# A causal-attention macaron layer on eight cores: set-up with casting loads, the inverse in two steps, and the exponential in two halves in long tiles

## What was changed

The c_attn and c_proj slabs are loaded by GpSimd's queue, which casts to bf16 in the transfer, straight into 32 places in buffers that are unused until later (lnT3, PT, y_sb and parts of q_sb, sq_sb, k_sb and v_sb). The c_attn loads start when the sixth feed-forward slab is there; the first xT load waits for the third. The casts on VectorE and ScalarE are gone, and so are the waits of the x loads for them. A fold takes two slabs and one copy of two banks, on ScalarE. Folds 0 to 7 stand behind the eight F1 units of the first tile, folds 8 to 11 between its query/key units. The c_proj folds (CF) and the constant row (CE) become units of the dense fill in step 1. The inverse is split: the logarithm stays at the end of a group of heads, its exponential (rinv) and the multiply that uses it stand one chunk later each. In the third and fourth tile of a sequence the four scores of a chunk are two pairs, SA and SB, next to each other, each with an exponential of its own over two banks; SA of a chunk waits for the first half of the exponential before, SB for the second. The V units of later tiles stand in other places.

```diff
@@ _ahead
     if n == 0:
         o += [("T2", 2), ("ap2", 3), ("T2", 3)]
         for m in range(8):
-            o += [("fold", m), ("QK", m)] + ([("R", m - 1)] if m > 0 else [])
+            o += [("QK", m)] + ([("fold", 8 + (m - 1) // 2)] if m % 2 else []) + ([("R", m - 1)] if m > 0 else [])
             o += [("NQ",)] if m == 5 else []
-        o += [("fold", 8), ("R", 7), ("fold", 9), ("NK",), ("fold", 10), ("MB",), ("fold", 11)]
-        o += [("V", j) for j in range(4)] + [("fold", f) for f in range(12, 16)] + [("ceff",)]
+        o += [("V", 0), ("R", 7), ("V", 1), ("NK",), ("V", 2), ("MB",), ("V", 3)]
+        for m, k in enumerate([k for k in o if k[0] == "F1"]):
+            o.insert(o.index(k) + 1, ("fold", m))
     else:
-        o += [("V", 0), ("T2", 2), ("ap2", 3), ("T2", 3)]
+        o += [("V", 0), ("T2", 2), ("ap2", 3), ("V", 1), ("T2", 3)]
...
+def _project():
+    return [("CF", 0, g, h) for g in range(4) for h in range(2)] + [("CE", 0, 0), ("CE", 0, 1)]
...
@@ _plan
+    if s == (1 if nt >= 3 else 0):
+        behind = _project()
...
-    o = [("S", s, 0)]
+    scores = ("SA", "SB") if t >= nt // 2 else ("S",)
+    o = [(k, s, 0) for k in scores]
...
         if c + 1 < 4 * n:
-            o.append(("S", s, c + 1))
+            o += [(k, s, c + 1) for k in scores]
         if c == 0 and s > 0:
+            o.append(("rinv", s - 1, 3))
+        if c == (1 if nt >= 3 else 0) and s > 0:
             o.append(("ymul", s - 1, 3))
         if c > 0:
             o.append(("PV", s, c - 1))
             if c % n == 0:
                 o.append(("end", s, c // n - 1))
             if c % n == 1 and c > n:
+                o.append(("rinv", s, c // n - 1))
+            if c % n == 2 and c > n:
                 o.append(("ymul", s, c // n - 1))
@@ pool_prog
+        def load_slab(k):
+            src = d_wattn[128 * k:128 * k + 128, :] if k < 24 else d_cpT[128 * (k - 24):128 * (k - 24) + 128, :]
+            pool.dma_start(out=slab(k), in_=src).then_inc(
+                *K.up("w_in%d" % (k // 2) if k < 24 else "cp_in", ("slab", k // 2), 16))
+
+        K.wait_ge(pool, "pool", "me_in2", 0)
         load_xT(0)
+        K.wait_ge(pool, "pool", "me_in5", 0)
+        for k in range(24):
+            load_slab(k)
         for k in plan:
             if k[0] in ("st1", "st2", "st3"):
                 rstd(*k)
+            elif k == ("fold", 0, 8):
+                for i in range(24, 32):
+                    load_slab(i)
@@ pe_prog
+        def exp_of(what, n, i):
+            half = what == "SA" and ("SA", n, i) in step_of
+            return "act_done", ("expA" if half else "exp", n, i)
...
-                K.wait_ge(pe, "pe", "act_done", ("exp",) + CHUNKS[e - 1])
-            for r in range(4):
+                K.wait_ge(pe, "pe", *exp_of(what, *CHUNKS[e - 1]))
+            for r in range(*parts_of(what)):          # SA: 0, 1; SB: 2, 3; S: all four
...
         def fold(f):
+            bk = 2 + 2 * (f % 2)
+            K.wait_ge(pe, "pe", "w_in%d" % f, ("slab", f))
...
             for k in (2 * f, 2 * f + 1):
-                K.wait_ge(pe, "pe", caster(k)[1], ("cast", k))
...
+                for c in range(8):
+                    mm = pe.matmul(PS[:, 512 * (bk + k % 2) + 64 * c:512 * (bk + k % 2) + 64 * c + 64],
+                                   slab(k)[:, 128 * c:128 * c + 128], bd_q if k < 8 else bd_kv, start=True, stop=True)
@@ act_prog
-            act.activation(PT4[:, e % 3, :, off:], PS3[:, 0:4, off:], AF.Exp, bias=bexp[:, b:b + 1]).then_inc(
-                *K.up("act_done", ("exp", n, i)))
+            lo, hi = parts_of(what)
+            act.activation(PT4[:, e % 3, lo:hi, off:], PS3[:, lo:hi, off:], AF.Exp, bias=bexp[:, b:b + 1]).then_inc(
+                *K.up("act_done", ("expA" if what == "SA" else "exp", n, i)))
```

More of the change, by code:

```diff
@@ L80 @@
          "cpb_in", "rope_in", "xt_in"]
-        + ["me_in%d" % i for i in range(8)]
+        + ["me_in%d" % i for i in range(8)] + ["w_in%d" % i for i in range(12)] + ["cp_in"]
         + ["xin%d" % i for i in range(NX)] + ["out%d" % i for i in range(NX)])
@@ L112, in _ahead @@
     elif n + 1 < ns:
-        for j, before in enumerate([("QK", n, 2), ("QK", n, 4), ("QK", n, 6), ("V", n, 1)]):
+        for j, before in enumerate([("QK", n, 2), ("QK", n, 4), ("QK", n, 6), ("V", n, 2)]):
             o.insert(o.index(before), ("st1", n + 1, j))
@@ L200, in _plan @@
     if s == ns:
-        return held + [("ymul", s - 1, 3)] + fill
+        return held + [("rinv", s - 1, 3), ("ymul", s - 1, 3)] + fill
     t = s % nt
@@ L331, in _lay_down, with slab @@
     PT4 = PT.ap().rearrange("p (b r t) -> p b r t", b=3, r=4)
-    disha = y_sb.bitcast(F32)
+    disha = lnT2.bitcast(F32)
     PS3 = PS.ap().rearrange("p (b w) -> p b w", b=8)
     PSB4 = PSB.ap().rearrange("p (b d w) -> p b d w", b=8, d=8)
-    wb = PT
+    cpb = lnT3.bitcast(F32)
+    def slab(k):
+        if k < 2:
+            return lnT3[:, 1024 * k:1024 * k + 1024]
+        if k < 6:
+            return PT[:, 1024 * (k - 2):1024 * (k - 2) + 1024]
+        if k < 12:
+            return y_sb[:, 1024 * (k - 6):1024 * (k - 6) + 1024]
+        if k < 14:
+            return q_sb[:, 2048 + 1024 * (k - 12):2048 + 1024 * (k - 12) + 1024]
+        if k < 16:
+            return sq_sb[:, 1024 * (k - 14):1024 * (k - 14) + 1024]
+        if k < 24:
+            kv, i = (k_sb, k - 16) if k < 20 else (v_sb, k - 20)
+            return kv[:, 2048 + 1024 * i:2048 + 1024 * i + 1024]
+        kv, i = (k_sb, k - 24) if k < 28 else (v_sb, k - 28)
+        return kv[:, 3 * 2048 + 1024 * i:3 * 2048 + 1024 * i + 1024]
     def bank(i, hi=512):
@@ L363, in _lay_down @@
     step_of = {k: s for s in range(-1, NS + 1) for k in _plan(s, bpc, seq)}
+    last_s = {k[1]: k for k in plan if k[0] in ("S", "SA", "SB")}
     def copier(what, n):
@@ L373, in emptied @@
         return "act_done" if k[0] == "R" else "dve_done", ("ev",) + k
-    UNITS = [k for k in plan if k[0] in ("F1", "T2", "CP", "T3", "QK", "R", "NQ", "NK", "MB", "V", "F2")]
+    UNITS = [k for k in plan if k[0] in ("F1", "T2", "CP", "T3", "QK", "R", "NQ", "NK", "MB", "V", "F2", "CF", "CE")]
     unit_no = {k: i for i, k in enumerate(UNITS)}
@@ L379, in dense @@
         return 6 + unit_no[k] % 2
[L381 to L391, removed]
     def sync_prog(sy):
@@ L406, in load_rope @@
                 sy.dma_start(out=dst[:], in_=src[:, T * t:T * t + T]).then_inc(*K.up("rope_in", n, 16))
[L408 to L416, removed]
         sy.dma_start(out=disha[:, 0:1024], in_=d_disha2).then_inc(*K.up("disha_in", 0, 16))
@@ L430, in sync_prog @@
         load_x(3)
[L431 to L436, removed]
         for i in range(4, min(NXA, NSUB)):
-            K.wait_ge(sy, "sync", caster(last[i])[1], ("cast", last[i]))
+            K.wait_ge(sy, "sync", "dve_done", ("me", i - 3))
             load_x(i)
+        K.wait_ge(sy, "sync", "pe_done", ("fold", 0))
+        sy.dma_start(out=cpb[0:1, 0:1024], in_=d_cpb).then_inc(*K.up("cpb_in", 0, 16))
         def keep_x1(i):
@@ L580, in qk @@
             if n == 0:
-                K.wait_ge(pe, "pe", "act_done", ("fold", 2 * m))
-                K.wait_ge(pe, "pe", "dve_done", ("fold", 2 * m + 1))
+                K.wait_ge(pe, "pe", "act_done", ("fold", m))
             for d in ds:
@@ L613, in value @@
             if n == 0:
-                K.wait_ge(pe, "pe", "act_done", ("fold", 22))
-                K.wait_ge(pe, "pe", "dve_done", ("fold", 23))
+                K.wait_ge(pe, "pe", "act_done", ("fold", 11))
             for d in ds:
@@ L641, in f2, with scores @@
                 mm.then_inc(*K.up("pe_done", ("F2", n, j, h)))
-        def scores(n, i):
+        def scores(what, n, i):
             t = n % NT
@@ L689, in fold @@
         def fold(f):
-            for k in (2 * f, 2 * f + 1):
-                K.wait_ge(pe, "pe", caster(k)[1], ("cast", k))
[L693 to L720, removed]
@@ L722, in const_row @@
-        def const_row():
-            for g in range(4):
[L725 to L730, removed]
+            bk = 2 + 2 * (f % 2)
@@ new lines, in fold @@
+            K.wait_ge(pe, "pe", "w_in%d" % f, ("slab", f))
+            if f >= 2:
+                K.wait_ge(pe, "pe", "act_done", ("fold", f - 2))
+            else:
+                K.wait_ge(pe, "pe", "dve_done", "biases")
+            for k in (2 * f, 2 * f + 1):
+                for c in range(8):
+                    mm = pe.matmul(PS[:, 512 * (bk + k % 2) + 64 * c:512 * (bk + k % 2) + 64 * c + 64],
+                                   slab(k)[:, 128 * c:128 * c + 128], bd_q if k < 8 else bd_kv, start=True, stop=True)
@@ new lines, in fold, with fold_cp @@
+            mm.then_inc(*K.up("pe_done", ("fold", f)))
+        def fold_cp(n, g, h):
+            bk = start_unit(("CF", n, g, h))
+            K.wait_ge(pe, "pe", "cp_in", ("slab", 15))
+            for o in range(2):
+                mm = pe.matmul(PS[64 * o:64 * o + 64, 512 * bk:512 * bk + 512], bd_l2o,
```

(112 more changed lines are left out.)

30 lines of the change are left out of this document (15 added, 15 removed).

## The computation

```python
def ffn(x, weight, disha):            # result + pooled @ disha
    result = einsum('bsd,od->bso', x, weight)
    pooled = x.reshape(*x.shape[:-1], 16, 64).sum(axis=-2)
    return result + pooled @ disha

def attn(x):                          # 16 heads of 64, latent 32 per head
    q, k, v = heads(split(x @ c_attn_w.T + c_attn_b))
    q, k, v = q @ q2l_w.T + q2l_b, k @ kv2l_w.T + kv2l_b, v @ kv2l_w.T + kv2l_b
    q, k = rope(q), rope(k)
    att = softmax(causal((q @ wqk_w.T + wqk_b) @ k.T * 32 ** -0.5))
    y = (att @ v) @ l2o_w.T + l2o_b
    return merge(y) @ cproj_w.T + cproj_b

x = x + 0.5 * ffn(layernorm(x))       # x: (32, 2048, 1024) f32
x = x + attn(layernorm(x))
x = x + 0.5 * ffn(layernorm(x))
```

## The kernel as it stood

| | |
|---|---|
| time, median of 3 | 2180.42 us (2180.06 to 2182.19) |
| the profiled execution | 2183.53 us |
| its span on the slowest core | 2182.0 us (all cores: 2170.2 to 2182.0) |
| TensorE busy | 1785.3 us (82%) |
| ScalarE busy | 1315.3 us (60%) |
| VectorE busy | 1169.1 us (54%) |
| GpSimd busy | 332.0 us (15%) |
| TensorE busy in 100 to 140 us | 25.26 of 40 us, granted clock 0.71 |
| TensorE busy in 400 to 600 us | 176.91 of 200 us, granted clock 0.99 |
| ScalarE idle before the exponential (L1045) | 612.7 us, 591.1 of it until the scores (L654) |
| TensorE idle before the scores (L654) | 152.2 us, 151.1 of it until the exponential |

### Its profile

One profiled execution on the slowest core, in us unless ns is written; L12 is line 12 of the kernel. 1 busy time (PEld: TensorE's weight loads), 2 busy tenths in 40 slices (PEclk: granted clock), 3 DMA queues, 4 the chain that ended last, 5 costly groups with the idle time before them and its releaser, 6 DMA issues.

```text
span 2182.0 us, 36746 instructions; the slowest of 8 cores (2170.2 to 2182.0 us)
## 1 busy us (share of the span) xinstructions
PE 1785.3 (82%) x13578; PEld 621.0 (28%) x13578; DVE 1169.1 (54%) x2038; ACT 1315.3 (60%) x985; POOL 332.0 (15%) x582
## 2 busy tenths in 40 slices
PE   3666878888887888888887888888887878888777
PEld 0222222323233232323233233332323223222222
DVE  5446555645546565646456654645555655643334
ACT  1233576767764466766774556676775456676772
POOL 0111221211112121111111221121111211010000
PEclk9778999999999899999999999999999989998999
DMA  7447121214123132313214122312314031111211
GB/s 227 129 156 222 35 68 54 69 64 126 49 76 95 54 87 78 93 54 107 78 54 116 54 78 83 97 54 76 110 44 126 35 78 61 42 40 40 78 39 68
DMA packets 65025, 179.62 MB, mean 82 GB/s; under 512 B 5970, under 2 KB 26706, under 8 KB 64852
## 3 DMA queue, kind: packets, MB, share of 16 engines
q1 hardware_dynamic: 47956, 160.50, 21.2%
q0 software_dynamic: 16896, 16.78, 5.1%
HBM read 126.92 MB, written 67.11 MB: 89 GB/s over the span
## 4 chain that ended last, share of the span: by engine, by line
PE 55%; ACT 18%; DVE 13%; issue 10%; DMA 2%; POOL 1%; SPq 0%; DVEq 0%; ACTq 0%; POOLq 0%
ACT PT L1045 16%; PE PS L584 9%; PE PS L654 8%; PE PS L637 8%; PE PS L561 8%; PE PS L680 5%; PE PS L628 5%; PE PS L617 4%; PE PS L685 3%; DVE bn L821 3%; DVE w_sb L877 2%; DVE ln_sb L839 2%; PE PS L626 1%; PE PS L573 1%; DMA x_sb<-ffnT 1%
## 5 line engine op out<-in xcount | busy, mean ns | idle before, releaser
L1045 ACT ACTIVATE PT<-PS,bexp 128x2048 bf16<-128x2048 f32 (+3 forms) x640 | 1094.3, 1710 | 612.7 <-PE PS L654 591.1
L654 PE MATMUL PS<-q_sb,k_sb 32*128 32x512 bf16 (+3 forms) x2560 | 239.2, 361 | 152.2 <-ACT PT L1045 151.1
L584 PE MATMUL PS<-lnT,wqk_w 128*128 128x512 bf16 x1024 | 276.8, 407 | 54.4 <-DVE wqk_w L954 15.7
L561 PE MATMUL PS<-me_w,xT_sb 128*128 128x512 bf16 x1024 | 277.7, 406 | 39.4 <-DVE x_sb L848 29.6
L637 PE MATMUL PS<-me_w,lnT 128*128 128x512 bf16 x1024 | 259.4, 384 | 13.4 <-DVE w_sb L877 5.9
L680 PE MATMUL PS<-PT,v_sb 128*32 128x512 bf16 (+3 forms) x2560 | 240.8, 366 | 18.5 <-DVE PT L924 15.3
L821 DVE BATCH_NORM_STATS2 bn<-x_sb 128x6 f32<-128x512 f32 x384 | 244.7, 679 | 3.3 <-DMA x_sb<-x 0.9
L685 PE MATMUL PS<-PT,consts_sb 128*32 128x512 bf16 (+3 forms) x2560 | 234.9, 356 | 0.0
L877 DVE SCALAR_TENSOR_TENSOR u_sb<-PS,bqk,cos_sb 128x512 bf16<-128x512 f32 x128 | 95.8, 748 | 212.4 <-PE PS L584 212.4
L503 POOL TENSOR_SCALAR vv<-mv 128x1 f32<-128x1 f32 x192 | 41.0, 214 | 985.8 <-DVE mv L824 984.9
L654 PEld LDWEIGHTS PS<-q_sb,k_sb 32*128 32x128 bf16 x2560 | 71.8, 91 | 417.3 <-issue 414.4
(11 more groups left out here) (87 smaller groups left out, 1551.8 us busy)
## 6 DMA issues: line engine op xcount, KB each, us to landing
x_sb<-x SPq DMA_DIRECT2D x64, 512.0 KB, 5.1
x_d<-x_sb SPq DMA_DIRECT2D x64, 512.0 KB, 2.9
x_sb<-x_d SPq DMA_DIRECT2D x64, 512.0 KB, 3.5
out<-x_sb SPq DMA_DIRECT2D x64, 512.0 KB, 2.7
xT_sb<-xT POOLq DMA_DIRECT2D x32, 512.0 KB, 9.8
x_sb<-w_attn SPq DMA_DIRECT2D x24, 512.0 KB, 4.9
x_sb<-ffnT SPq DMA_DIRECT2D x8, 512.0 KB, 17.9
x_sb<-cprojT SPq DMA_DIRECT2D x8, 512.0 KB, 7.7
```

Of the source, the lines that this page charges most:

```text
L561: mm = pe.matmul(bank(bk), xT3[:, d, 128 * j:128 * j + 128], me_w[:, 1024 * d + 512 * h:1024 * d + 512 * h + 512], start=(d == 0), stop=(d ...
L584: mm = pe.matmul(bank(bk), wqk_w[:, 1024 * d + 128 * m:1024 * d + 128 * m + 128], lnT2_3[:, d, :], start=(d == 0), stop=(d == 7))
L654: mm = pe.matmul(PS[:, 512 * r + off:512 * r + 512], k_sb[32 * r:32 * r + 32, 2048 * kt + T * g + 128 * (c % 4): 2048 * kt + T * g + 128 * ...
L1045: act.activation(PT4[:, e % 3, :, off:], PS3[:, 0:4, off:], AF.Exp, bias=bexp[:, b:b + 1]).then_inc(*K.up("act_done", ("exp", n, i)))
```

## Timing with the edit

Faster: a run takes 3.5% less time than it did.

The changed kernel takes 2104.07 us, median of 4 runs, against 2181.22 us: the ratio is 0.9645 (0.9626 to 0.9664), 77 us less. One of the 4 runs, 2212.97 us, fell in a slower state, with one die at a clock of 0.87 to 0.89, and is left out of the ratio, as such runs are in all that follows.

What follows compares the result with a forecast made beforehand. The prediction took the set-up before the first exponential, then mostly TensorE with 132.7 us of waits for the exponential, as the bounds. It summed 2180 - 35 (set-up) - 12 (halves) - 6 (inverse) = 2127, predicting 2128 us, range 2095 to 2158.

Steps and rivals of the forecast that it cites:

- The set-up: Before the first exponential: shorter query/key units 23 us, shorter gap about 10, projection's fold and late x loads 12; 45 us.
- From the first to the last of the eight query/key units: Set-up: without folds alternating, a query/key unit should cost about 4 us, not 6.9; 23 us less over eight.
- the gap to the first value unit: Set-up, from 128.59 to 145.02 us: forecast to shrink by about 10 us.
- the rest: Set-up: the projection's fold and late x loads, forecast to give 12 us more.
- The projection's fold: Moved behind the first scores: 12 us gained with late x loads, some 10 returning as TensorE work in second tile.
- The set-up's net: 45 us from the set-up, less some 10 returning as TensorE work in the second tile: net 35 us.
- The later inverse: Group ends: the 629 ns inverse one chunk later spares next scores part of it, 64 x 0.1 = 6 us.
- The exponential in halves: Long tiles: first pair's scores run under the second half; 12 us off 132.7 us of waits, nothing where TensorE sets pace.
- The price: Long tiles: halves cost ScalarE 0.26 us more per full-width chunk, some 352 chunks, about 90 us of ScalarE time.
- The slower side: Slow casting transfers lose the set-up's 35 us, added ScalarE time costs 20: 2200 us; slower by over 0.2%, chance 0.04.

## Review

### Why the prediction came out in range, and which terms were off

The main cause of the 77 us is the new set-up: the kernel before with the set-up alone took 2133.9 us, 48 us less than before (ratio 0.9781). The exponential's inverse, and the multiply that uses it, moved one chunk later give 17 us on top of that (2117.2 us), and the split exponential together with the moved value units the last 13 (2104.1 us). The forecast was 2128 us, a gain of 53. Its direction and its sum for the set-up held; that the 24 us it lacked stayed within a range of 63 us is in part the width of that range.

- **The set-up, forecast as the first exponential 45 us earlier.** The sum was right term by term. From the first to the last of the eight query/key units it forecast 23 us less, and it was 22 (from 80.39 to 128.59 us before, from 83.60 to 109.61 after, 3.7 us a unit instead of 6.9); for the gap to the first value unit 10, and it was 13; for the rest 12, and it was 11. It left out that the first unit now starts 3 us later, because eight folds stand ahead of it. Together that is 43 us on the slowest cores and 41.5 by their medians. The reason for the units and the gap was only partly right: the forecast gave them to the folds no longer standing between the units. With the casting loads kept but every fold back in front of its unit, a unit still took 5.1 us, the first exponential came only 8 us later than with the whole change and the kernel took 2109.6 us. Most of the gain is therefore not the order; it lies in what that kernel kept: casting loads, no casts on two engines, no ring of four buffers and x loads that no longer wait for the casts. None of these was put back alone, so this part is by subtraction: 41.5 less 8 for the order and 12 for the projection leaves about 21 us. TensorE's clock was higher too, 0.92 against 0.69 of full speed from 80 to 125 us: eight matmuls of a unit take 1.89 us at full and 3.59 at half speed.
- **The projection's fold, forecast to give 12 us with x loads and to cost 10 again.** Right: put back in the set-up it made the first exponential 11.8 us later and the second tile 11.4 us shorter. The kernel then took 2107.0 us, 3 more than with the move, which is within noise.
- **The set-up's net, forecast at 35 us.** With the set-up alone the kernel gained 48 us. Of these 28 are the forecast's own account, 41 us in the set-up less 13 in the second tile. It put the other tiles at nothing, and they gave some 18 us, though the planned order of work in them is unchanged. They spent less time at the half clock (142 us after the first exponential in place of 165), by the estimate below some 8 us of it. Why is open.
- **The later inverse, forecast at 6 us as shorter waits for the next scores.** This is the term that was mis-sized: it measured 17 us beside the set-up alone and 30 us in the full kernel, which took 2134.3 us with it taken back. The step that failed is the sizing by its effect on the next exponential. The waits before the full-width scores changed by only 4 us (132.6 to 128.7) and all gaps of TensorE by 6. What changed more is its clock: it spent 142 us at 1.2 instead of 2.4 GHz with the inverse together and 114 without, in the full kernel 139 and 100. If all work at half speed takes twice the time, that is worth at most 14 and 19 us. By the cores of one program, where 1 us more at the half clock goes with 0.34 us more time, the estimate is 10 and 13. With 6 and 8 us of gaps that covers most of the 17 but not the 30. The Trainium skill, "TensorE: Matmul & The Clock Gate", Part 1, says that TensorE's throttled state is the default and activity releases it. By that rule fewer stalls at the group ends would also mean less time at the half clock. The traces fit that, without proving it: when the inverse moved later, the falls of the clock in the first 16 us behind a group's logarithm, about half of all time, went from 174 to 143 (sum of the eight cores) and the others from 63 to 68; in the full kernel they went from 155 to 112 and from 74 to 71. Which stall counts is open. VectorE's wait for the inverse, in front of the multiply, fell from 49.9 to 23.8 us in the first of these two comparisons, and the multiply was never moved by itself.
- **The exponential in halves, forecast at 12 us.** Taken back alone it is 11.5 us in the time, but 5 us by the median of all cores, so the agreement is in part luck. The reason given, scores under the second half, is right where ScalarE sets the pace: in the last tile a full-width chunk went from 2.7 us to 2.4 on average, and the tile from 162.8 to 146.8 us with the halves as the only difference. In fourth tiles that dense work fills, where the forecast had no gain and slightly longer waits, the halves cost 2 to 3 us each. The price was put too high, 90 us more of ScalarE time where it is 64: a half takes 1.11 us, but the second of two starts 1.01 us after the first. TensorE's waits before full-width scores fell by 57 us, but these matmuls grew by 54 us (183.0 to 237.0): four 32-row matmuls ran side by side in 0.40 us, and each pair now takes 0.39. The Trainium skill, "TensorEngine Tiling (Array Packing)", Key Properties, says that different tiles can run matmuls in parallel. The rows agree, and a second pair that must wait for its half of the exponential loses that overlap.
- **The moved value units, for which the forecast had no term.** They are worth about 9 us by the median of all cores, with the exponential whole or in halves (2112.3 to 2103.6 and 2107.4 to 2098.9 us). In the time of the slowest core they show only together with the halves. Why is open.
- **The slower side, forecast at 2200 us if casting loads came too slowly.** The loads do set the chain from 26.8 to 70.9 us, but feed-forward units run between the folds that wait for them, and the set-up is shorter all the same. The 64 us of added ScalarE work fell into its idle time, 541 us before exponentials even after the change.

### What to carry to other kernels

When a dependent pair of short instructions closes a group (a logarithm and its exponential here), put the second one behind the next long instruction; price it by TensorE's clock as well as by its waits, since by the estimate above about half of this gain went with the time at the half clock. Split a long operation only where its engine sets the pace: the same split was worth 16 us in the one tile without dense work and lost 2 to 3 us in each filled one. Work moved from a set-up into a later tile that is full returned at most 3 of 12 us; the casting loads, with the casts and the small buffer ring taken out, brought some 21 us for which no later tile paid. When the slowest core sets the time, compare the median of the cores too: it showed gains of 5 to 9 us that the time hid.

### What the runs showed of the hardware

- A casting load of a 512 KB slab from GpSimd's queue cost that engine 0.55 to 0.67 us to issue: 24 of them were issued in 13 us, beside other loads, and DMA moved 214 GB/s from 30 to 80 us, against 122 before. The Trainium skill, "DMA: Bandwidth & Descriptors", SWDGE vs HWDGE vs iDMA, says that only GpSimd's path casts in a transfer; no run here tries another.
- An exponential of 2048 columns took 1.967 us, two of 1024 columns in direct turn 2.12 us from the first start to the last end (median of 431 such pairs), 0.15 us more; their listed lengths, 2 x 1.114 us, overlap by 0.10.
- The later inverse is worth 17 us without the exponential in pairs and the moved value units and 30 with them (17 and 27 by the median of all cores). Pairs and value units add up by the median (5 and 9 us, both 13), but not by the slowest core (2 and 1.5, both 13).
- The clock's records after the first exponential hold only full and half speed. Among cores running the same program, 1 us more at the half clock went with 0.34 us more time.
- With pairs in the last tile only, one core at a lower clock (0.961 against 0.969 to 0.974) hid 9 us that the median of the cores showed, since the slowest core is the time. It was another core in other runs.
